# Two mixtures of experts: loops written out, gathers three halves ahead, the second mixture scattering into the output

## What was changed

`experts` is written out in full, with no loops and no registers. The copies of the indices are gone: each indirect DMA reads its numbers out of `index`. Rows, weights and results have four buffers of one half each instead of two of one expert (rows) or one half (results), gathers are issued by the half, three halves ahead of the scatters, the second products of a half are placed between the chunks of the next half's first products, into two banks, and a half's results are weighed after the first chunk of the half two later. The second mixture's `acc` is the kernel's output; its scatters have the last token's row as their bound, and what lies above it is dropped. The spare rows of `acc` are no longer zeroed, and the copy at the end is gone.

```diff
-                        sp.dma_start(acc[behind, :], zero[:, 0:D]).then_inc(x_stored, 16)
                         sp.dma_start(table[behind, :], zero[:, 0:table.shape[1]]).then_inc(x_stored, 16)
...
-    LG = HALVES
-    SLOTS = 2 * HALVES
+    LEAD = 3
+    NR = 4
...
-        rows = sb("rows", [P, 2, n_t, row])
+        rows = sb("rows", [P, NR, nh, row])
...
-        res = sb("res", [P, 2, nh, D])
+        res = sb("res", [P, NR, nh, D])
-        ps_d = a.ps(f"{name}_ps_d", [P, 512])
+        ps_d = a.ps(f"{name}_ps_d", [P, 2, 512])
...
+        landed = lambda m: 16 * nh * (m // NR + 1)
...
             def _(pool):
-                def body(i):
-                    for k in range(SLOTS):
-                        if k % HALVES == 0 and ok(e := 2 * i + k // HALVES, n_exp):
...
-                            nc.gpsimd.tensor_copy(from_now[:, par, :], blk(index, e)).then_inc(from_done, 1)
-                            pool.wait_ge(from_done, e + 1)
...
-                run_bodies(pool, n_bodies, 2, last, body)
+                def gather(m):
+                    e, hh, q = m // HALVES, m % HALVES, m % NR
+                    if m >= NR:
+
+                        pool.wait_ge(rowsT_made, m - NR + 1)
+                        pool.wait_ge(weight_done, m - NR + 1)
+                    for t in range(nh):
+                        at = hh * nh + t
+                        nc.gpsimd.indirect_dma_start(
+                            out=rows[:, q, t, :], out_offset=None, in_=table,
+                            in_offset=bass.IndirectOffsetOnAxis(ap=index[:, e, at:at + 1], axis=0),
+                            bounds_check=n_rows - 1, oob_is_err=True).then_inc(gathered[q], 16)
+
+                def scatter(m):
+                    e, hh, q = m // HALVES, m % HALVES, m % NR
+                    if hh == 0:
+                        for before in range(max(m - HALVES, 0), m):
+
+                            pool.wait_ge(added[before % NR], landed(before))
+                    pool.wait_ge(res_done, m + 1)
+                    for t in range(nh):
+                        at = hh * nh + t
+                        nc.gpsimd.indirect_dma_start(
+                            out=acc, out_offset=bass.IndirectOffsetOnAxis(ap=index[:, e, at:at + 1], axis=0),
+                            in_=res[:, q, t, :], in_offset=None, compute_op=ALU.add,
+                            bounds_check=last_row, oob_is_err=last_row == n_rows - 1).then_inc(added[q], 16)
+                for m in range(LEAD):
+                    gather(m)
+                for m in range(N):
+                    if m + LEAD < N:
+                        gather(m + LEAD)
+                    scatter(m)
...
             def _(dve):
...
+                cut_in(0)
+                cut_rows(0)
+                for m in range(N + 2):
+                    for ch in range(CK + 1):
+                        if m < N:
...
+                            if ch >= 1:
+                                cut_hidden(m, ch - 1)
+                        if ch == 0 and m >= 2:
+                            weigh(m - 2)
+                        if ch == 1 and m + 1 < N:
+                            cut_rows(m + 1)
+                    if m % HALVES == 0 and m // HALVES + 1 < n_exp:
+                        cut_in(m // HALVES + 1)
...
             def _(pe):
...
+                turn(0)
+                for m in range(N + 1):
+                    for ch in range(CK):
+                        if m < N:
+                            first(m, ch)
+                        if ch == 0 and m + 1 < N:
+                            turn(m + 1)
+                        if m >= 1:
+                            for t in range(nh):
+                                if t == ch - 1 or (ch == CK - 1 and t >= ch):
+                                    second(m - 1, t)
...
-def copy_out(nc, name, acc, out):
...
-                sp.dma_start(out.rearrange("(a b) p d -> a (b p d)", a=16),
-                             acc[0:T].rearrange("(a n) d -> a (n d)", a=16)).then_inc(copied, 16)
...
-    acc1 = internal("acc1", [T + EXTRA, D])
+    out_rows = out.rearrange("b p d -> (b p) d")
...
-                        n_t=2, gated=False, index=index, table=table1, row=D + N_EXP1, acc=acc1)
+                        n_t=2, gated=False, index=index, table=table1, row=D + N_EXP1, acc=out_rows, last_row=T - 1)
...
-        copy_out(nc, "M1", acc1, out)
```

More of the change, by code:

```diff
@@ L1486, in _, with experts @@
                 sp.wait_ge(loaded, 32)
-def experts(nc, c, name, dram_w, *, n_exp, n_t, gated, index, table, row, acc):
+def experts(nc, c, name, dram_w, *, n_exp, n_t, gated, index, table, row, acc, last_row):
     F = 512
@@ L1534, in experts @@
         ps_u = a.ps(f"{name}_ps_u", [P, 2, 512]) if gated else None
-        ps_d = a.ps(f"{name}_ps_d", [P, 512])
-        started = sem("started")
-        from_done = sem("from_done")
-        to_done = sem("to_done")
+        ps_d = a.ps(f"{name}_ps_d", [P, 2, 512])
         weight_done = sem("weight_done")
-        gathered = [sem("gathered0"), sem("gathered1")]
+        gathered = [sem(f"gathered{q}") for q in range(NR)]
         weights_in = [sem("weights_in0"), sem("weights_in1")]
@@ L1550, in experts @@
         res_done = sem("res_done")
-        added = [sem("added0"), sem("added1")]
+        added = [sem(f"added{q}") for q in range(NR)]
         left = hid_done if gated else hid_lo_done
+        landed = lambda m: 16 * nh * (m // NR + 1)
         with nc.Block() as block:
@@ L1557, in _ @@
             def _(sp):
-                def load(e, par):
-                    for n, src in enumerate(dram_w[:-1]):
[L1560 to L1571, removed]
+                for e in range(n_exp):
+                    par = e % 2
+                    if e >= 2:
+                        sp.wait_ge(in_cut_lo, e - 1)
+                        sp.wait_ge(out_cut_lo, e - 1)
+                    for n, src in enumerate(dram_w[:-1]):
+                        sp.dma_start(w_in[:, par, n], src[e]).then_inc(weights_in[par], 16)
+                    sp.dma_start(w_out[:, par], dram_w[-1][e].rearrange("(k p) d -> p k d", p=P)).then_inc(weights_in[par], 16)
@@ L1620, in _ @@
+                for m in range(LEAD):
[4 more added lines that the diff above has]
+                    scatter(m)
+                for m in range(N - NR, N):
+                    pool.wait_ge(added[m % NR], landed(m))
             @block.scalar
             def _(act):
[L1622 to L1655, removed]
-                            nc.scalar.activation(rows_hi[:, off % 2, :], ps_t[:, 0:n_col], ACT.Copy).then_inc(rows_hi_done, 1)
-                            if off % HALVES == 0:
-                                e, e2, par = 2 * i + off // HALVES, i + off // HALVES // 2, (off // HALVES) % 2
-                                act.wait_ge(weights_in[par], 16 * len(dram_w) * (e2 + 1))
-                                if not isinstance(e, int) or e >= 2:
-                                    act.wait_ge(down_made, HALVES * (e - 1))
-                                nc.scalar.activation(out_hi[:, par], w_out[:, par], ACT.Copy).then_inc(out_cut_hi, 1)
[L1664 to L1669, removed]
-                            nc.scalar.activation(in_hi[:, par], w_in[:, par], ACT.Copy).then_inc(in_cut_hi, 1)
@@ L1671, in _, with cut_in @@
-                run_bodies(act, n_bodies, 2, last, body)
+                def cut_in(e):
+                    par = e % 2
+                    act.wait_ge(weights_in[par], 16 * len(dram_w) * (e // 2 + 1))
+                    if e >= 2:
+                        act.wait_ge(gu_made, CK * HALVES * (e - 1))
+                    nc.scalar.activation(in_hi[:, par], w_in[:, par], ACT.Copy).then_inc(in_cut_hi, 1)
+                    if e >= 2:
+                        act.wait_ge(down_made, HALVES * (e - 1))
+                    nc.scalar.activation(out_hi[:, par], w_out[:, par], ACT.Copy).then_inc(out_cut_hi, 1)
@@ new lines, in cut_rows, with cut_hidden @@
+                def cut_rows(m):
+                    act.wait_ge(rowsT_made, m + 1)
+                    if m >= 2:
+                        act.wait_ge(gu_made, CK * (m - 1))
+                    nc.scalar.activation(rows_hi[:, m % 2, :], ps_t[:, 0:n_col], ACT.Copy).then_inc(rows_hi_done, 1)
+                def cut_hidden(m, part):
+                    if gated:
+                        act.wait_ge(hid_done, CK * m + part + 1)
+                    if m >= 2:
+                        act.wait_ge(down_made, m - 1)
+                    to = hid_hi[:, m % 2, part, :]
+                    if gated:
+                        ins = nc.scalar.activation(to, hid[:, part % 2, :], ACT.Copy)
+                    else:
+                        act.wait_ge(gu_made, CK * m + part + 1)
+                        ins = nc.scalar.activation(to, ps_g[:, part % 2, 0:n_col], ACT.Relu)
+                    ins.then_inc(hid_hi_done, 1)
@@ new lines, in _ @@
+                cut_in(0)
+                cut_rows(0)
```

(132 more changed lines are left out.)

105 lines of the change are left out of this document (3 added, 102 removed).

## What the kernel has to compute

```python
def _L0_ffn_ref(hidden_states, gate_w, Wg, Wu, Wd, Sg, Su, Sd):
    # 16 experts, D = 128, I = 512, T = 8192, C = 1024 tokens for each expert
    scores = jax.nn.softmax(flat_x @ gate_w.T, axis=-1).T
    topk_weight, topk_idx = jax.lax.top_k(scores, C)
    xg = flat_x[topk_idx]
    g = jnp.einsum('ecd,eid->eci', xg, Wg)
    u = jnp.einsum('ecd,eid->eci', xg, Wu)
    h = jax.nn.gelu(g, approximate=False) * u
    eo = jnp.einsum('eci,edi->ecd', h, Wd) * topk_weight[..., None]
    flat_out = jnp.zeros_like(flat_x).at[topk_idx.reshape(-1)].add(eo.reshape(-1, d))
...
def _L1_ffn_ref(input_emb, w_router, wi, wo):
    # 8 experts, 2 groups of tokens, 2 experts for each token, 80 slots for each group and expert
    ...
    expert_in = jnp.einsum('gtec,gth->egch', dispatch, x)
    h = jax.nn.relu(jnp.einsum('egch,ehf->egcf', expert_in, wi))
    expert_out = jnp.einsum('egcf,efh->egch', h, wo)
    y = jnp.einsum('gtec,egch->gth', combine, expert_out)
...
    x = x + _L0_ffn_ref(_layernorm(x, axis=-1), ...)
    ...
    x = x + _L1_ffn_ref(_layernorm(x, axis=-1), ...)
    return x
```

## Where the time went without the edit

| | before |
|---|---|
| median of 3 runs | 2478.3 us (2471.37 to 2496.45) |
| profiled execution: own time / span | 2473.97 us / 2472.1 us |
| granted TensorE clock, mean | 0.821 of full speed |
| busy: PE / DVE / ACT / POOL | 74% / 56% / 46% / 47% of the span |
| first mixture's experts, first gather to last scatter issued | 942.1 to 1445.1 us |
| second mixture's experts, likewise | 2364.1 to 2449.5 us |

### One profiled run, no edit

The page is one execution under the profiler, slowest core; times in us unless marked ns, Lnnn a source line. Parts: engine busy times, 40 slices in busy tenths (PEclk is TensorE's granted clock), DMA queues, the critical chain, the costliest instruction groups (busy, mean ns, idle before and its releaser), DMA issues. The chain is left out here.

```text
span 2472.1 us, 74360 instructions
## 1 busy us (share of the span) xinstructions
PE 1828.6 (74%) x30382; PEld 1240.9 (50%) x30382; DVE 1379.5 (56%) x3139; ACT 1129.0 (46%) x1614; POOL 1156.6 (47%) x1113
## 2 busy tenths in 40 slices
PE   5888889999679395666666616999989999966452
PEld 2555566666567293444434412555555555546331
DVE  3677665454567774545444424777774444426931
ACT  2677677575234003333333302666666666621021
POOL 4445454352236103777777733777774333212033
PEclk9999999695579656888888855999999999955566
DMA  5444444343211002333333233333333343323033
GB/s 163 136 139 146 140 143 129 111 147 93 76 33 51 17 2 76 63 62 62 62 61 62 37 49 120 112 122 123 122 123 115 114 120 115 113 88 99 5 78 94
DMA packets 224427, 230.10 MB, mean 93 GB/s; under 512 B 60176, under 2 KB 170569, under 8 KB 224073
## 3 DMA queue, kind: packets, MB, share of 16 engines
q1 hardware_dynamic: 198792, 205.87, 27.5%
q0 software_dynamic: 25344, 20.01, 6.1%
HBM read 147.24 MB, written 82.75 MB: 93 GB/s over the span
## 5 line engine op out<-in xcount | busy, mean ns | idle before, releaser
L478 DVE TENSOR_REDUCE A_row_max<-A_ps_ring 128x8 bf16<-128x1024 f32 (+1 forms) x512 | 516.8, 1009 | 318.3 <-PE A_ps_ring L564 314.2
L379 ACT ACTIVATE A_probs<-A_ps_ring 128x1024 f32<-128x1024 f32 (+1 forms) x512 | 524.7, 1025 | 314.8 <-PE A_ps_ring L643 311.5
L661 PE MATMUL A_ps_o<-A_probs,A_v_ones 128*32 128x128 f32 (+1 forms) x8192 | 355.1, 295 | 16.8 <-POOL A_probs L366 15.4
L1612 POOL DMA_INDIRECT acc<-M_experts_res,M_experts_to_now x144 | 231.1, 1605 | 133.5 <-issue 81.0
L661 PEld LDWEIGHTS A_ps_o<-A_probs,A_v_ones 128*32 128x32 f32 (+1 forms) x8192 | 205.3, 114 | 78.7 <-POOL A_probs L366 18.0
L579 PE MATMUL A_ps_ring<-A_q_parts,A_k_parts 32*128 32x128 f16 x4096 | 217.5, 227 | 0.0
L643 PE MATMUL A_ps_ring<-A_max_rows,sel 32*128 32x128 bf16 x4096 | 213.1, 225 | 0.0
L564 PE MATMUL A_ps_ring<-A_k_parts,A_q_parts 32*128 32x128 f16 (+1 forms) x4096 | 193.2, 214 | 25.1 <-ACT A_probs L379 18.0
L564 PEld LDWEIGHTS A_ps_ring<-A_k_parts,A_q_parts 32*128 32x128 f16 x4096 | 114.4, 96 | 155.2 <-issue 131.9
L1590 POOL DMA_INDIRECT M_experts_rows<-table,M_experts_from_now x144 | 155.4, 1079 | 60.6 <-issue 39.3
L1764 PE MATMUL M_experts_ps_t<-ident,M_experts_rows 128*128 128x128 f32 x144 | 31.7, 353 | 193.1 <-DMA M_experts_rows<-table,M_experts_from_now 193.1
(11 more groups left out here) (232 smaller groups left out, 4210.9 us busy)
## 6 DMA issues: line engine op xcount, KB each, us to landing
A_q_parts<-parts_q SPq DMA_DIRECT2D x128, 256.0 KB, 3.2
parts_q<-A_q_both SPq DMA_DIRECT2D x64, 256.0 KB, 2.2
A_k_parts<-parts_k SPq DMA_DIRECT2D x64, 256.0 KB, 3.2
numerators<-A_raw SPq DMA_DIRECT2D x64, 256.0 KB
A_outT<-numerators SPq DMA_DIRECT2D x64, 256.0 KB, 3.2
A_outT<-reciprocals SPq DMA_DIRECT2D x64, 256.0 KB, 3.3
A_k_parts<-parts_k SPq DMA_DIRECT2D x64, 154.0 KB, 2.7
parts_k<-A_k_both SPq DMA_DIRECT2D x32, 256.0 KB, 3.0
```

Of the source, the lines that this page charges most:

```text
L379: nc.scalar.activation(probs[0:nk, n % 4, :], ring[0:nk, (2 * s) % 3].rearrange("p j n -> p (j n)"), ACT.Exp, scale=scale).then_inc(exp_do ...
L478: nc.vector.tensor_reduce(row_max[:, b % 2, 2 * half:2 * half + 2, 0:4], ring[:, (2 * s + 1) % 3, :, 0:4 * nk].rearrange("p j (g k) -> p j ...
L661: ins = mm(ps_o[32 * g:32 * g + VW, j * P:(j + 1) * P], v_ones[0:nk, q % 3, r, 4 * j + g, :], probs[0:nk, n % 4, (4 * jj + g) * P:(4 * jj ...
L1612: nc.gpsimd.indirect_dma_start(out=acc, out_offset=bass.IndirectOffsetOnAxis(ap=to_now[:, off % 2, t:t + 1], axis=0), in_=res[:, off % 2, ...
```

## Expected

GpSimd was taken to bound the first mixture, the TensorE, ScalarE and VectorE chain the second; 60 + 20 + 17 = 97 us off 2478 gave 2381 us, range 2350 to 2415.

## Measured

| | before | changed |
|---|---|---|
| median | 2484.2 us (4 runs, 2471.4 to 2496.5) | 2415.2 us (4 runs, 2414.2 to 2419.4) |
| profiled execution: own time / span | 2473.97 / 2472.1 us | 2415.54 / 2413.8 us |

A forecast was written before the change was run, and what follows sets the result against it.

The forecast's parts named there:

- 60 us off the first mixture: First mixture: index copies removed and gathers interleaved with scatters save 53 us over 16 experts plus some 7 us.
- 20 off the second: Second mixture, eight experts: about 8.5 us an expert instead of 11, 20 us saved.
- 17 off the end: End of the kernel: the output copy goes whole, with the hand-over before it 17 us saved.
- GpSimd's own work: First mixture: eight gathers and eight scatters with their gaps hold GpSimd 26.3 us an expert, its floor.
- the waits behind them: First mixture, GpSimd: with two kinds of index copy, the missing 4 us of the 30.3 us period.
- I take 27 us: First mixture: period an expert after the change, above GpSimd's 26.3 us floor; 16 x 3.3 = 53 us saved.
- start and drain together: First mixture, its start and its drain: some 7 us more saved.
- 11 each: Second mixture before the change: eight experts take 85 us, so 11 us an expert.
- 8.5: Second mixture after the change: the TensorE, ScalarE and VectorE chain with weight cuts decides, about 8.5 us an expert.
- The two zeroing stores: Stores that zero the spare rows of `acc`: their removal was claimed to be worth nothing.
- The rival that did not come: GpSimd's shared queue: late landings cost 4 us per four scatters, 128 us against 97, ending at 2509 us; slower 0.03.

## Review

### Why the prediction was too low by 34 us

The forecast was 2381 us (2350 to 2415): 60 us off the first mixture, 20 off the second, 17 off the end. The measured median, 2415.2 us (before: 2484.2), lies at the upper end of that range, just above it, and in the profiled executions the three parts are 28.5, 9.7 and 15.6 us.

**The main cause of what was measured.** The kernel gained by three things. The copy of 4 MB at the end is gone (21.1 us behind the last scatter became 5.5). GpSimd's index copies and the waits behind them are gone, 1.8 us for each expert of the first mixture: with the old order kept, the loops written out and the copies gone, that mixture's experts took 476.8 us, with the whole change 476.1 us, and before 504.6 us. The second mixture's experts went from 87.0 to 77.3 us, of which 5.2 came with those copies and loops and 4.5 with the new order. The new order itself, interleaved gathers three halves ahead, won nothing net in the first mixture: it took away a wait of 2.7 us an expert (for the landing of the last expert's scatters) and brought one of 2.4 us (for results to scatter). These are readings of single traces; the same code of the first mixture's experts took 504.6 us in one execution and 510.8 in another.

**Right: GpSimd's own work was named as the pace-setter before.** Sixteen indirect DMAs an expert with their gaps take 26.2 us (the forecast wrote 26.3, its own terms add up to 26.2), with index copies and a wait on top. The copies cost 1.8 us an expert. The wait was in the forecast only as "the waits behind them"; it is 2.7 us in which GpSimd stands, once an expert, until the scatters of the expert before have landed. The period itself had been read from one pair of gathers, 30.3 us; over 13 experts it is 30.8, an error that worked the other way.

**The step that failed: the period after the change, "I take 27 us".** The period is the time from one expert's scatters to the next's. The forecast described the chain that would keep GpSimd from its floor (results weighed only after the first chunk of the half two later, whose rows wait for their gathers), but guessed its price at 0.7 us an expert. It is 2.7: the period was 28.9 us. The chain is a loop of 27.4 to 30.7 us a lap. In the shortest lap the gathers take 7.0 us to the turn on TensorE, turn to weighed result 11.9, the hand-over 0.9 and the group of scatters ahead of the next gathers 7.5; a lead of three halves puts two of them, just one expert, in a lap. The forecast had 16 experts at 30.3 less 27, 3.3 us each, 53 us; the trace has 13 in steady state at 1.9, 24 us. That the loop sets the period was shown from both sides. With the gathers four halves ahead and nothing else changed, GpSimd's wait for results from 1000 to 1400 us fell from 33.2 to 0.3 us, the period to 26.9 us, which is GpSimd's own work there, and the kernel to 2380.7 us. With only the weighing moved up, at the lead of three, the period was 27.3 us and the kernel took 2386.6. With the gathers two halves ahead each half took a whole lap, 28.4 us, and the kernel 2870.1 us, in a single run. TensorE's work was not it: its busy time over these experts was 308.6 us before, 313.4 with the change and 308.6 with the lead of four, while they took 504.6, 476.1 and 443.8.

**A smaller miss in the same mixture.** 7 us were forecast for start and drain together. Measured to the first scatter, the start won 5.1 us; the first expert's two halves of 512 rows won 3.2 from there (28.1 us for 31.2, against the 1.9 of any other expert); but the drain, from the 29th half's scatters on, got 4.0 us longer (38.0 for 34.0), and in it GpSimd stood 5.96 us for the results of the 30th half. Together that is 4.3 us.

**The second mixture: 20 forecast, 9.7 measured.** The whole stretch of 85 us was divided by eight experts, "11 each", and 8.5 set against it. But filling and draining are in that stretch. Over the four experts between the first expert's first scatter and the fifth's, the period went from 9.6 to 8.4 us: the forecast's 8.5 was right, its 11 was not. That is 4.7 us. The first scatter came 2.4 us later after the first gather (22.6 us for 20.2), and from the fifth expert's scatters on the end was 7.4 us shorter (21.1 for 28.4). A share for each expert must not hold what does not repeat.

**The end: 17 forecast, 15.6 measured.** That was right but for 1.4 us: behind its last scatter every one of the six kernels without the copy still has 5.5 to 5.6 us. With this part alone changed, the stretch was 5.5 us as well, and the kernel took 2464.8 us against 2483.2 (ratio 0.9892, interval 0.9779 to 1.0005, so not clear by the times alone). The two zeroing stores, put at nothing, lie between the mixtures, where that kernel took 912.7 us for 917.4, less than executions differ by anyway.

**The rival that did not come.** The forecast's way to a slower kernel was late landings, from scatters and gathers in one queue. The median gather landed 2.8 us after its issue, 2.6 before, and scatters 3.3 us in both: 0.2 us later and no later, where 4 us for each group of four scatters had been set down. The Trainium skill's "DMA: Bandwidth & Descriptors", in "Anatomy of one DMA — SWDGE (gpsimd) path", gives a fit of 2.0 us and the bytes at 436 GB/s; an estimate by it for 128 rows of 144 floats is 2.2 us, and for a scatter's 128 rows of 128 floats about the same. The traces have more, for scatters by 1.1 us, and the measured numbers decide. That section also puts most of a small DMA's time down as fixed; the transfers here are all of nearly one size, so no run shows it.

### What to carry to other kernels

What a prefetch lead gives is the number of tiles in a lap: follow one tile from its prefetch through every engine's program order to the instruction that lets the next prefetch be issued, add the lap up from durations, and divide by the tiles in it (here lead minus one). If the result is above the limiting engine's own time for a tile, prefetch further or move a late step up; one more tile of lead, in the buffers that were there, was worth 34 us here (2415.2 to 2380.7). And take periods over many tiles in steady state, with fill and drain apart.

### What the runs showed of the hardware

The order in which GpSimd's instructions stand changed nothing in the gap between two indirect DMAs that wait for nothing: 0.30 us, whether gather after gather, scatter after gather or the other way round, and the same with the indices read straight out of a 128x16x8 tile. A scatter in which part of the indices lies above the bound took as long as one without: in the second mixture, with order and copies as before, the median of 16 was 1.59 us with rows dropped and 1.59 without. In the stretch shown below, TensorE's clock fell as it stood waiting for rows: over 1190 to 1196 us, busy, the granted clock was 1.00 of full speed, over 1196 to 1204 us, nearly idle, 0.75, over 1204 to 1208 us 0.65, and from 1208 on 1.00, with matmuls of 512 columns at 0.63 us in the slow part (1.2 GHz) and 0.38 us after it (2.4 GHz). So in this lap TensorE's first work behind the wait, the turn and most of the next chunk, ran at half the clock. The stretches of the changed kernel (length, busy us of TensorE, its weight loads, VectorE, ScalarE and GpSimd with counts, granted clock, DMA share, GB/s):

```profile
1190.00:1196.00 6.00, 5.72 (x54) 3.47 (x51) 5.06 (x9) 4.55 (x9) 5.09 (x4) 1.00 0.37 33
1196.00:1204.00 8.00, 0.18 (x1) 0.18 (x2) 3.02 (x4) 1.06 (x3) 6.48 (x6) 0.75 0.55 144
1204.00:1208.00 4.00, 4.00 (x24) 2.35 (x25) 0.11 (x1) 0.74 (x2) 3.29 (x3) 0.65 0.37 33
1208.00:1214.00 6.00, 5.79 (x54) 3.52 (x52) 5.13 (x9) 3.90 (x8) 4.87 (x4) 1.00 0.36 48
```
